# First group of k tiles cut from four tiles to three, statistics a tile ahead, a fifth x slot

### What does this kernel compute?

```python
def _layernorm(x, axis=-1, eps=1e-5):
    m = jnp.mean(x, axis=axis, keepdims=True)
    v = jnp.var(x, axis=axis, keepdims=True)
    return (x - m) / jnp.sqrt(v + eps)

def _L0_attn_ref(x, W_qkv, W_proj, b_proj):        # x (8, 4096, 1024) f32, 16 heads
    qkv = (x @ W_qkv.T).reshape(B, N, 3, h, d).transpose(2, 0, 3, 1, 4)
    q, k, v = (qkv[0], qkv[1], qkv[2])
    q = jnp.exp(-0.5 * jnp.square(q))
    k = jnp.exp(-0.5 * jnp.square(k))
    kv = jnp.einsum('bhnd,bhne->bhde', k, v)
    k_sum = k.sum(axis=2)
    z = 1.0 / (jnp.einsum('bhnd,bhd->bhn', q, k_sum) + 1e-06)
    out = jnp.einsum('bhnd,bhde,bhn->bhne', q, kv, z)
    return out.transpose(0, 2, 1, 3).reshape(B, N, C) @ W_proj.T + b_proj

def _L0_ffn_ref(x, weight, bias):                  # both operands in blocks of 32, FP6 E2M3 grid
    xq, xs = _mx_quantize(x2)
    wq, ws = _mx_quantize(w2)
    xd = (xq * xs[..., None]).reshape(x2.shape)
    wd = (wq * ws[..., None]).reshape(w2.shape)
    return xd @ wd.T + bias

x = x + _L0_attn_ref(_layernorm(x), W_qkv, W_proj, b_proj)
x = x + _L0_ffn_ref(_layernorm(x), weight, bias)
```

### What does the change do?

The groups begin at tiles 0, 3, 9, 15, 21, 27 instead of 0, 4, 10, 16, 22, 27: the first has three tiles instead of four, the fifth six instead of five. Tile 3 is therefore transposed by DMA instead of TensorE, and its x and that of tile 4 are loaded behind the first `wf` load. A fifth x slot takes a free quarter of the `wq` buffer, and tile n + 5 is loaded after the normalisation of tile n. In the opening VectorE takes the statistics of tile n + 1 before it normalises tile n, and ScalarE computes the reciprocal deviation one tile ahead as well. The filler products go from 18, 8, 6 to 25, 7, 3. The PSUM banks of the first units are dealt anew. In the tail three ffn products of tile 28 and two of tile 30 move ahead of a transpose.

```diff
 D = 1024
 NTOK = 4096
 NT = NTOK // 128
-FIRST = 4
-STARTS = (0, 4, 10, 16, 22, 27, NT)
+FIRST = 3
+STARTS = (0, 3, 9, 15, 21, 27, NT)
 NG = len(STARTS) - 1
 LNS = 11
...
-    mv = sbt("mv", [128, 4 * 2], F32)
+    mv = sbt("mv", [128, 5 * 2], F32)
...
-    xld = [sem("xld%d" % i) for i in range(4)]
+    xld = [sem("xld%d" % i) for i in range(5)]
...
-    ltr = [sem("ltr%d" % i) for i in range(4)]
+    ltr = [sem("ltr%d" % i) for i in range(5)]
...
         return ap.rearrange("p (c i) -> p c i", c=8)
     def xs1(n):
-        return xa[:, (n % 4) * D:(n % 4 + 1) * D]
+        return wq[:].bitcast(F32)[:, 3 * D:4 * D] if n % 5 == 4 else xa[:, (n % 5) * D:(n % 5 + 1) * D]
     def xs2(n):
         return gt[:, ((n + 4) % 8) * D:((n + 4) % 8 + 1) * D]
     def x1_loaded(n):
-        return 16 * sum(not 1 <= m < FIRST for m in range(n % 4, n + 1, 4))
+        return 16 * sum(not 1 <= m < FIRST for m in range(n % 5, n + 1, 5))
     def x2_loaded(n):
         return 16 * (n // 8 + 1)
...
         return lnT[:, n * D + c * 128:n * D + (c + 1) * 128]
     def ln_moved(n):
-        return 16 * (n // 4 - FIRST // 4 + 1)
+        return 16 * len(range(n, FIRST - 1, -5))
     def group_of(n):
         return sum(s <= n for s in STARTS) - 1
...
     units = [("k", 0, n) for n in range(FIRST)] + [("k", 1, 0), ("k", 1, 1)]
-    banks = [0, 1, 2, 3, 4, 5]
-    units += [("g", 0, 0, c) for c in range(6)] + [("k", 1, 2), ("k", 1, 3), ("g", 0, 0, 6), ("g", 0, 0, 7)]
-    banks += [0, 1, 2, 3, 0, 1, 2, 3, 0, 1]
+    banks = [0, 1, 2, 3, 4]
+    units += [("g", 0, 0, c) for c in range(6)] + [("k", 1, 2), ("g", 0, 0, 6), ("g", 0, 0, 7)]
+    banks += [5, 0, 1, 2, 5, 0, 1, 2, 5]
     units += [("g", 0, 1, c) for c in range(8)]
-    banks += [2, 3, 4, 5, 0, 1, 2, 3]
+    banks += [0, 3, 4, 1, 2, 5, 0, 3]
     for g in range(1, NG):
         units += [("k", h, n) for n in range(STARTS[g], STARTS[g + 1]) for h in range(2)]
-        banks += [(4 + i) % 6 for i in range(len(banks), len(units))]
+        banks += [i % 6 for i in range(len(banks), len(units))]
         units += [("g", g, h, c) for h in range(2) for c in range(8)]
-        banks += [2 + i % 4 if g == NG - 1 else (4 + i) % 6 for i in range(len(banks), len(units))]
+        banks += [2 + i % 4 if g == NG - 1 else i % 6 for i in range(len(banks), len(units))]
     unit_no = {u: i for i, u in enumerate(units)}
     def count(kind, i):
...
     def sync_program(e):
         def load1(n):
-            e.dma_start(out=xs1(n), in_=x_d[128 * n:128 * (n + 1), :]).then_inc(xld[n % 4], 16)
+            e.dma_start(out=xs1(n), in_=x_d[128 * n:128 * (n + 1), :]).then_inc(xld[n % 5], 16)
         def load2(n):
             e.dma_start(out=xs2(n), in_=x_d[128 * n:128 * (n + 1), :]).then_inc(x2l[n % 8], 16)
...
             e.dma_start(out=xs1(n), in_=x_d[128 * n:128 * (n + 1), :]).then_inc(xlp[n - 1], 16)
         e.wait_ge(wk_s[3], 16)
         wf_load(0)
+        for n in range(FIRST, 5):
+            load1(n)
         for n in range(NT):
             e.wait_ge(nrm, n + 1)
             if n >= FIRST:
-                e.dma_start_transpose(out=chunks(lnt(n)), in_=lns(n)).then_inc(ltr[n % 4], 16)
-            if n + 4 < NT:
-                load1(n + 4)
+                e.dma_start_transpose(out=chunks(lnt(n)), in_=lns(n)).then_inc(ltr[n % 5], 16)
+            if n + 5 < NT:
+                load1(n + 5)
             if n == 6:
                 wf_load(1)
...
                 e.matmul(ffp[:, 0:512].rearrange("p (b k) -> p b k", k=128), ident[:],
                          ident[:].unsqueeze(1).broadcast_to([128, 4, 128]), start=True, stop=True)
-        idle_products(18)
+        idle_products(25)
         tr_ln(0)
-        idle_products(8)
+        idle_products(7)
         tr_ln(1)
-        idle_products(6)
+        idle_products(3)
         e.wait_ge(wk_s[0], 16)
         for n in range(2):
             e.wait_ge(tev, n + 1)
...
             k_unit(0, n, range(2, 4))
         e.wait_ge(tev, 3)
         k_unit(0, 2, range(4))
-        tr_ln(3)
         e.wait_ge(wk_s[2], 16)
-        for n in range(3):
+        for n in range(FIRST):
             k_unit(0, n, range(4, 8))
-        e.wait_ge(tev, 4)
-        k_unit(0, 3)
         e.wait_ge(wk_s[3], 16)
         for n in range(2):
             k_unit(1, n, range(4))
...
             g_unit(0, 1, c)
         for g in range(1, NG):
             for n in range(STARTS[g], STARTS[g + 1]):
-                e.wait_ge(ltr[n % 4], ln_moved(n))
+                e.wait_ge(ltr[n % 5], ln_moved(n))
                 k_unit(0, n)
                 k_unit(1, n)
             if g < NG - 1:
...
             proj(n, 0)
             proj(n, 1)
         ffn(NT - 4, 0)
+        ffn_half(NT - 4, 1, range(3))
         o, p, q = range(NT - 3, NT)
         e.wait_ge(zrc, NT)
         e.wait_ge(xq, o + 1)
         tail_transposes(o, range(8))
-        ffn(NT - 4, 1)
+        ffn_half(NT - 4, 1, range(3, 8))
         e.wait_ge(rs1, NT - 1)
         e.wait_ge(tel, 1)
         ffn_half(o, 0, range(8))
...
         ffn_half(p, 0, range(4))
         e.wait_ge(tel, 3)
         ffn_half(p, 0, range(4, 8))
+        ffn_half(p, 1, range(2))
         e.wait_ge(xqh, 1)
         tail_transposes(q, range(4))
-        ffn_half(p, 1, range(8))
+        ffn_half(p, 1, range(2, 8))
         e.wait_ge(xqh, 2)
         e.wait_ge(tel, 4)
         tail_transposes(q, range(4, 8))
...
         e.drain().then_inc(cst, 1)
         def stats1(n):
-            q = n % 4
+            q = n % 5
             if 1 <= n < FIRST:
                 e.wait_ge(xlp[n - 1], 16)
             else:
-                e.wait_ge(xld[q], x1_loaded(n))
+                e.wait_ge(xld[n % 5], x1_loaded(n))
             e.bn_stats(bns(n, 0), xs1(n)[:, 0:512])
             e.bn_stats(bns(n, 1), xs1(n)[:, 512:1024])
             e.drain()
             e.bn_aggr(mv[:, 2 * q:2 * q + 2], bn(n)).then_inc(st1, 1)
         def norm1(n):
-            q = n % 4
+            q = n % 5
             e.wait_ge(rst, n + 1)
             if n >= LNS:
                 e.wait_ge(gmm, 16 * (group_of(n - LNS) + 1))
...
                 e.wait_ge(wtr[j % 2], 16 * (j // 2))
             quant(l2w(j), xdw(j), wfq, small[:])
-        for n in range(FIRST):
-            stats1(n)
-            norm1(n)
+        stats1(0)
+        stats1(1)
+        norm1(0)
+        stats1(2)
+        norm1(1)
+        norm1(2)
         quant_w(0)
+        stats1(3)
         stats1(4)
-        stats1(5)
-        for n in range(4, 8):
+        for n in range(3, 8):
             ln_step(n)
         done = 8
...
     def scalar_program(e):
         def rstd1(n):
-            q = n % 4
+            q = n % 5
             e.wait_ge(st1, n + 1)
             e.activation(lv[:, q:q + 1], mv[:, 2 * q + 1:2 * q + 2], AF.Ln, bias=eps5[:])
             e.drain()
...
         def scale_ln(n):
-            q = n % 4
+            q = n % 5
             e.drain()
             e.activation(nm[:, q:q + 1], mv[:, 2 * q:2 * q + 1], AF.Copy, bias=0.0, scale=-1.0)
             e.drain()
...
         e.activation(lv[:, 0:1], eps5[:], AF.Ln, bias=eps5[:])
         e.drain()
-        for n in range(FIRST):
-            rstd1(n)
-            evict_ln(n)
+        rstd1(0)
+        rstd1(1)
+        evict_ln(0)
+        rstd1(2)
+        evict_ln(1)
+        evict_ln(2)
         for n in range(FIRST):
             k_half(0, n)
         for c in range(6):
             first_sum(0, c)
         k_half(1, 0)
-        rstd1(4)
+        rstd1(3)
         k_half(1, 1)
         k_half(1, 2)
-        rstd1(5)
-        k_half(1, 3)
+        rstd1(4)
         for c in range(6, 8):
             first_sum(0, c)
-        rstd1(6)
+        rstd1(5)
         for c in range(8):
             first_sum(1, c)
             if c in (1, 4):
-                rstd1(7 + c // 4)
-        done = 9
+                rstd1(6 + c // 4)
+        done = 8
         for g in range(1, NG):
             s, end = STARTS[g], STARTS[g + 1]
             for n in range(s, end):
...
                 e.wait_ge(wtr[0], 64)
                 e.wait_ge(wtr[1], 64)
-                for m in range(NT - 4, NT):
-                    e.wait_ge(ltr[m % 4], ln_moved(m))
+                for m in range(NT - 5, NT):
+                    e.wait_ge(ltr[m % 5], ln_moved(m))
                 for i in range(4):
                     e.dma_start(out=wq[:, 2048 * i:2048 * (i + 1)].rearrange("p (c o) -> p c o", c=2),
                                 in_=wq_d[:, 2 * i:2 * i + 2, :]).then_inc(wq_s[i], 16)
...
```

More of the change, by code:

```diff
@@ L68, in build_nc @@
     bn6 = sbt("bn6", [128, 24], F32)
-    mv = sbt("mv", [128, 4 * 2], F32)
-    nm = sbt("nm", [128, 4], F32)
+    mv = sbt("mv", [128, 5 * 2], F32)
+    nm = sbt("nm", [128, 5], F32)
     rsum = sbt("rsum", [128, 4], F32)
     ssq = sbt("ssq", [128, 4], F32)
-    lv = sbt("lv", [128, 4], F32)
-    rstd = sbt("rstd", [128, 4], F32)
-    nb = sbt("nb", [128, 4], F32)
+    lv = sbt("lv", [128, 5], F32)
+    rstd = sbt("rstd", [128, 5], F32)
```

(1 more changed line is left out.)

### What did one profiled run look like?

One profiled execution on the slowest core, in us unless ns is written; L12 is line 12 of the kernel. 1 busy time (PEld: TensorE's weight loads), 2 busy tenths in 40 slices (PEclk: granted clock), 3 DMA queues, 4 the chain that ended last, 5 costly groups with the idle time before them and its releaser, 6 DMA issues.

```text
span 588.3 us, 9551 instructions; the slowest of 8 cores (585.2 to 588.3 us)
## 1 busy us (share of the span) xinstructions
PE 575.4 (98%) x2752; PEld 262.9 (45%) x2752; DVE 452.3 (77%) x633; ACT 319.2 (54%) x614; POOL 295.2 (50%) x152
## 2 busy tenths in 40 slices
PE   7899899999999999999999999999999999999996
PEld 3444444444444444544444444444444444444443
DVE  4385779478487603767999999999899899989996
ACT  3576626627627264156564655646465464645573
POOL 2050250440620843138675757566574756657783
PEclk9999999999999999999999999999999999999999
DMA  8959865857845599876445666685665656566343
GB/s 188 218 162 237 188 206 131 180 121 174 164 115 85 61 152 174 157 193 148 96 134 143 176 147 167 139 161 144 143 179 139 154 148 162 151 144 172 73 150 143
DMA packets 120194, 90.01 MB, mean 153 GB/s; under 512 B 104400, under 2 KB 104656, under 8 KB 119888
## 3 DMA queue, kind: packets, MB, share of 16 engines
q1 hardware_dynamic: 117984, 81.02, 57.0%
q0 software_dynamic: 2160, 8.39, 8.9%
HBM read 55.57 MB, written 16.78 MB: 123 GB/s over the span
## 4 chain that ended last, share of the span: by engine, by line
PE 82%; DMA 6%; DVE 4%; DVEq 2%; SPq 2%; issue 1%; ACTq 1%; ACT 1%; POOL 0%; POOLq 0%
PE mm L470 19%; PE att L499 17%; PE ffp L514 15%; PE att L421 6%; PE ffp L421 6%; PE mm L409 5%; PE mm L421 4%; PE att L409 4%; PE ffp L409 4%; DMA xa<-x 3%; DMA wa<-wk 2%; DMA wq_sb<-wf 1%; ACTq L928 1%; SPq L320 1%; SPq L308 1%
## 5 line engine op out<-in xcount | busy, mean ns | idle before, releaser
L1064 POOL TENSOR_TENSOR kacc<-kacc,ring 128x1024 f32<-128x1024 f32 x30 | 64.4, 2148 | 118.6 <-ACT ring L932 64.8
L1102 POOL TENSOR_TENSOR ring<-ring,zr 128x1024 bf16<-128x1024 bf16 x32 | 60.8, 1901 | 118.1 <-DVE zr L789 118.1
L470 PE MATMUL mm<-wq_sb,lnT 128*128 128x512 bf16 x512 | 116.4, 379 | 0.0
L499 PE MATMUL att<-wa,ring 128*128 128x512 bf16 x496 | 112.1, 379 | 0.1
L514 PE MATMUL ffp<-wd_sb,ring 128*128 128x512 bf16 x464 | 105.0, 379 | 0.0
L1094 POOL TENSOR_TENSOR gt<-gt,ring 128x1024 f32<-128x1024 f32 x32 | 75.5, 2361 | 11.2 <-DMA ring<-bffn 10.0
L1098 POOL TENSOR_TENSOR gt<-gt,ring 128x1024 f32<-128x1024 f32 x32 | 75.5, 2360 | 3.3 <-ACT xa L968 3.2
L470 PEld LDWEIGHTS mm<-wq_sb,lnT 128*128 128x128 bf16 x512 | 50.0, 98 | 60.2
L499 PEld LDWEIGHTS att<-wa,ring 128*128 128x128 bf16 x496 | 48.5, 98 | 58.8 <-issue 0.5
L514 PEld LDWEIGHTS ffp<-wd_sb,ring 128*128 128x128 bf16 x464 | 45.3, 98 | 54.7 <-issue 0.4
L956 ACT ACTIVATE nm<-rsum 128x1 f32<-128x1 f32 x32 | 6.5, 202 | 111.6 <-DVE gt L826 111.6
(11 more groups left out here) (115 smaller groups left out, 771.1 us busy)
## 6 DMA issues: line engine op xcount, KB each, us to landing
xa<-x SPq DMA_DIRECT2D x32, 512.0 KB, 6.1
gt<-x SPq DMA_DIRECT2D x32, 512.0 KB, 5.3
out<-gt SPq DMA_DIRECT2D x31, 512.0 KB, 3.9
wq_sb<-wf SPq DMA_DIRECT2D x8, 512.0 KB, 6.6
wq_sb<-wq POOLq DMA_DIRECT2D x4, 512.0 KB, 12.0
xa<-wp POOLq DMA_DIRECT2D x4, 512.0 KB, 22.9
wa<-wv POOLq DMA_DIRECT2D x2, 1024.0 KB, 18.1
wa<-wk POOLq DMA_DIRECT2D x3, 512.0 KB, 13.3
```

The source lines that it names most:

```text
L470: m = e.matmul(mm[h], lnT_tile(c, n), w_cols(wq, c, 512 * h), start=(c == 0), stop=(c == 7))
L499: m = e.matmul(pro(n)[:, 512 * g:512 * (g + 1)], qT(n)[:, 128 * c:128 * (c + 1)], w_half(wa, c, g), start=(c == 0), stop=(c == 7))
L1064: e.tensor_tensor(ksr[:] if n == NT - 1 else kacc[:], kacc[:], kts(n), ALU.add).then_inc(kac, 1)
L1102: e.tensor_tensor(heads(qtm(n)), heads(qtm(n)), zs(n).broadcast_to([128, 16, 64]), ALU.mult).then_inc(qzd, 1)
```

### How fast was the old version?

| | us |
|---|---|
| time, median of 2 runs | 589.36 (589.36 to 589.37) |
| time of the profiled execution | 589.81 |
| its span, slowest core (core 2) | 588.3 |
| spans of cores 0 to 7 | 588.0, 585.2, 588.3, 587.9, 585.2, 587.3, 586.4, 585.3 |
| TensorE busy | 575.4 (98%) |
| VectorE, ScalarE, GpSimd busy | 452.3 (77%), 319.2 (54%), 295.2 (50%) |
| TensorE busy, 0 to 20 us | 14.45 |
| TensorE busy, 20 to 50, 50 to 60, 60 to 70 us | 30.00, 9.35, 9.07 |
| share of the DMA engines, 34 to 36 and 42 to 44 us | 0.00, 1.16 |

### What was expected?

TensorE, busy 98% of the span, was taken to bound the kernel, so only its idle time could move. Opening -0.7, first-phase waits +1.3, fifth slot -0.5 and tail -0.35 gave -0.25 us: 589.1 us, from 586.2 to 592.2.

### Did it help?

Run time went up by 0.62%.

| | before | after |
|---|---|---|
| time, median us | 589.84 (11 runs) | 593.5 (12 runs) |
| ratio to before, 95% interval | | 1.0062 (1.0046 to 1.0078) |
| span of the profiled execution, slowest core, us | 588.3 | 593.5 |
| mean of the eight spans, us | 586.7 | 589.0 |
| spread of the eight spans, us | 3.1 | 7.0 |

The change costs 0.6%, some 3.7 us. The forecast was 589.1 us, from 586.2 to 592.2. The slowest core of the profiled execution is core 7 now.

What follows compares the result with a forecast made beforehand.

Steps and rivals of the forecast that it cites:

- The opening: Before TensorE first works without a break (19.41 us before): three tiles and earlier normalisation take about 0.7 us off the loss.
- The waits in the first phase: TensorE asks for tiles 3 and 8 sooner than their supply moves, so its waits there grow by 1.3 us in all.
- the old 0.65: The 0.65 us that TensorE already waited for tile 8's DMA transpose at 59.52 us in the kernel before.
- the supply: Transposed tiles reaching TensorE, hanging on the wf load issued at 21.37 us; taken to come 1 to 2 us earlier.
- The fifth slot for x: Later tiles load earlier, taking 0.5 us off the 0.93 us wait for the exponential at 68.59 us.
- The tail: Moved products fill two gaps; only two products filling the 0.35 us gap at 578.91 us count, gaining 0.35 us.
- the first gap: Tail, at 569.64 us: three products fill this 0.48 us gap, but VectorE's chain takes that back.
- The way to the other side: DMA queue saturated from 40 us, tile 8's transpose no earlier, TensorE waits 3.5 us for it: 592.0 us.

### Why was the prediction wrong?

**What costs the time.** A first group of three tiles has TensorE ask for the next tiles 3.5 us (half a tile's products) to 6.9 us sooner, and their supply (load of x, statistics and normalisation on VectorE, DMA transpose, with the ffn weight's load, quantisation and transpose among them) doesn't come that much sooner. TensorE idles, and on the slower cores its clock falls to half as well. With the first group set back to four tiles, with its banks and orders, and the rest of the change kept, the ratio to before went from 1.0062 to 0.9989. With the three tiles kept, and the weight's load, quantisation and transpose moved behind the tiles and ScalarE's order freed, it went to 1.0006.

**The account on the slowest cores.** When TensorE starts the sums of the second group it has 32 products (6.90 us) less behind it than before. It would have to be there at 60.45 us (67.35 before, the 66.42 us of core 2 with its wait of 0.93 us, less 6.90). It is there at 66.72 us on core 7: 6.3 us late. The spans differ by 5.2 us; the last 526.8 us are some 1 us shorter than the same work before.

**The opening: 0.7 us were forecast, and half of it came on the slowest core.** Before, the transposes of a fourth tile came at 19.41 us and the products behind them started at 19.85; the same products start at 19.51 us now, 0.34 us sooner. The fourth of the five pieces of the k weights had landed (the ffn weight's load is issued then) at 18.4 to 22.3 us on the eight cores, 20.0 in the mean, against 20.3 to 22.1, 21.2 in the mean. But the slowest core is the one where they came at 22.3, and there TensorE waited 0.65 us for a piece of them.

**The waits in the first phase: 1.3 us were forecast over the old 0.65; this is the step that failed.** On the slowest core TensorE waited 4.06 + 0.82 us for the exponentials of tiles 1 and 2, in the middle of the first group, and its clock then stood at 0.50 up to about 44 us: the 21 products from 38.72 to 46.00 took 7.28 us, 2.75 more than at 0.2157 us each. That is 4.88 + 2.75 = 7.6 us where the forecast had 1.3 + 0.65. The two products between 37.15 and 38.72 cost 0.3 us more at the lower clock. Less the old waits (0.65 and 0.93 us) and the 0.34 us of the opening it comes to 6.0 of the 6.3 us.

Two things were wrong in that step. The first is the supply, which was taken to come 1 to 2 us sooner. The first transpose by DMA, now of tile 3, was issued at 34.3 us in the mean over the eight cores against 35.7 for tile 4 before, 1.3 us sooner. But tiles 4 to 8, ahead of which TensorE now has 3.5 us of products less, had theirs issued 0.6 to 1.4 us later than before (tile 8 at 52.1 us in the mean against 50.6). On the slowest core not even the first came sooner: the weight load was issued at 22.28 us (21.37 on the slowest core before) and the first transpose by DMA at 37.77 (35.70). This is what decides the time, since ScalarE put right alone changed nothing (ratio 1.0065, below). The second is ScalarE, which was not followed at all. It was to compute tile 3's reciprocal deviation ahead of those exponentials and stood 4.75 us for statistics that VectorE takes only behind the weight's quantisation. Before, ScalarE came to the same place for tile 4 at 33.48 us and did not wait, since TensorE and its exponentials were later by a tile:

```profile
33.48 0.29 ACT L900 ACTIVATE lv<-mv,eps 128x1 f32<-128x1 f32 x1
```

The Trainium skill ("PSUM — Partial Sum Buffer", Engine vs sequencer instructions) calls ScalarE's queue strictly first in, first out; the trace agrees: tile 2's products were done at 31.6 us, and ScalarE squared them only at 36.9.

**Where the wait stands is not the cause.** With ScalarE's deviations moved behind the exponentials the time stayed (ratio 1.0065), and TensorE stood 2.2 to 3.6 us in front of tile 3. With 3.0 us of filler products in the wait the clock held and the time stayed too (1.0073), with up to 2.50 us in front of tile 8. With tiles 3 and 4 ahead of the weight but ScalarE's order kept it rose (1.0100), with 4.3 to 4.7 us for a PSUM bank that ScalarE had not emptied; with the order freed as well the waits went to tiles 5 to 8 (1.0050). Only taking work out from in front of the later tiles, with these edits kept, brought the time down: the weight's first transpose behind tile 9's took the wait for tile 8 away on seven of eight cores (1.0022), and its quantisation behind tile 9 most of the rest (1.0006).

**The clock was left out of the sum.** The forecast priced waits by their length. The cores whose two waits were 0.9 and 0.8 us kept the granted clock at 1.00, and so did one with 1.5 and 0.8; the three that waited 3.2 us or more, and then 0.6 to 0.8, fell to half, and two in between (1.6 and 1.9 us) fell for a shorter time. How much a kernel would get back with the clock alone isn't shown: where fillers kept it up, TensorE waited for tile 8 and the time did not fall.

**The fifth slot for x: 0.5 us were forecast, and the wait it was to shorten is gone.** That is the wait of 0.93 us for an exponential at the second group's first sum; no core has it in the changed kernel, nor with four tiles. No run takes the slot back alone, so that it is the slot which removed the wait is not shown.

**The tail: 0.35 us were forecast, and 0.54 came.** Between the last projection's start and the last products 19.88 us pass instead of 20.42. The forecast had the filling of the first gap (0.48 us) taken back in full; 0.32 us of it were, by 0.13 us more at the next transposes and a new gap of 0.19. The kernel with four tiles has the tail's edits too, and is 0.1% below before.

**The way to the other side had the direction and, by luck, nearly the size.** It said that tile 8's transpose lands no earlier and that TensorE waits 3.5 us for it, and gave 592.0 us. That transpose was indeed issued later than before, but TensorE did not wait for it in the changed kernel, since it had already lost more than that in the first group; and the fall of the clock was not in it. With filler products in the wait of the first group TensorE did wait for tile 8, up to 2.5 us.

### What carries over to other kernels?

When an edit lets the bounding engine run ahead, write down for each thing it will ask for the old time of arrival and the new time of asking, on the slowest core, and follow every engine in order that stands between: a tiny operation placed ahead of an urgent one passes on its own wait in full. A wait that disappears in one place is worth nothing until the next late input has been looked up. The time is the slowest core's, and the cores don't lose alike (the shortest span went from 585.2 to 586.5 us, the longest from 588.3 to 593.5), so do the sum for the core whose inputs land last.

### What did the runs show of the hardware?

A DMA transpose of one tile (128 x 1024 in 2 bytes) landed 3.0 us after its issue at best and 8.9 at worst in these runs, and its issue on SyncE took 1.22 us in quiet stretches and up to 4.0 us in busy ones (at 53.78 us on core 2 of the kernel before, with a DMA share of 1.14 from 50 to 60 us); that of weight rows took up to 5.2 us. What stands behind it in that queue waits as long: on core 7 of the changed kernel the weight's transpose was issued at 50.92 us for 3.20 us, and the next load at 54.22. TensorE's clock stayed at the lower level for some 5 us of unbroken products after a wait (38.70 to 44 us on core 7), and a tile of 16 products behind a wait of 3.55 us took 5.30 us instead of 3.62. The length of one wait alone didn't decide it: a tile behind a wait of 1.98 us took 5.30 us on one core, and one behind 2.88 us took 3.61 on another.
